# Eight gathers of a recommender's attention replaced by a one-hot product with the table

**Profile.** The page is one execution under the profiler, slowest core; times in us unless marked ns, Lnnn a source line. Parts: engine busy times, 40 slices in busy tenths (PEclk is TensorE's granted clock), DMA queues, the critical chain, the costliest instruction groups (busy, mean ns, idle before and its releaser), DMA issues.

```text
span 277.3 us, 1493 instructions; the slowest of 8 cores (276.3 to 277.3 us)
## 1 busy us (share of the span) xinstructions
PE 142.9 (52%) x415; PEld 61.2 (22%) x415; DVE 59.9 (22%) x181; ACT 48.2 (17%) x91; POOL 236.1 (85%) x344
## 2 busy tenths in 40 slices
PE   1013662646364562636454563636465372849684
PEld 1001221221212121221212121221322121323361
DVE  3100101202010101202010114255161136302462
ACT  1000101112010101111111105111210120122333
POOL 4989898989898988989898989898988989898950
PEclk9999997557575557575575555665555768686797
DMA  3210101001010101010101000010101010101120
GB/s 89 21 24 20 24 19 22 20 20 22 19 26 19 24 19 24 19 24 20 23 20 23 20 21 22 19 26 19 25 19 24 19 24 20 24 19 23 22 19 1
DMA packets 5761, 6.28 MB, mean 23 GB/s; under 512 B 2764, under 2 KB 2904, under 8 KB 5752
## 3 DMA queue, kind: packets, MB, share of 16 engines
q0 software_dynamic: 5440, 5.58, 10.0%
q1 hardware_dynamic: 312, 0.60, 0.9%
HBM read 6.17 MB, written 0.00 MB: 22 GB/s over the span
## 4 chain that ended last, share of the span: by engine, by line
POOL 84%; issue 10%; DMA 2%; PE 1%; DVE 0%; POOLq 0%; ACT 0%
POOL hist L268 55%; POOL idle L267 27%; POOL items L268 1%; POOL sparse_rows L268 1%; DMA sparse_rows<-sparse_table,idx 1%; DMA raw<-index 1%; POOLq L81 0%; PE ffn L326 0%; DVE low L656 0%; PE sums L337 0%; PE ffn L344 0%; PE turned L330 0%; PE early_bank L344 0%; ACT score L517 0%; PE ffn L346 0%
## 5 line engine op out<-in xcount | busy, mean ns | idle before, releaser
L268 POOL DMA_INDIRECT hist<-table,idx x160 | 152.5, 953 | 26.4 <-issue 26.4
L267 POOL MEMSET idle<- 128x384 uint8 x170 | 74.0, 435 | 3.6 <-DVE idx L534 3.5
L290 PE MATMUL turned<-packed,hist 128*128 128x128 f32 x80 | 22.0, 427 | 70.1 <-DMA hist<-table,idx 70.1
L296 PE MATMUL pre<-hist_t,w_hist 128*80 128x512 f32 (+1 forms) x42 | 39.5, 1042 | 10.9 <-ACT hist_t L437 10.9
L576 DVE TENSOR_TENSOR prod_t<-turned,item_t 128x512 f32<-128x512 f32 (+1 forms) x21 | 14.0, 666 | 142.9 <-ACT hist_t L437 142.9
L298 PE MATMUL pre<-prod_t,packed 128*80 128x512 f32 (+1 forms) x42 | 35.9, 957 | 0.0
L303 PE MATMUL mid<-hidden,packed 80*64 80x256 f32 (+1 forms) x84 | 17.2, 497 | 26.2 <-ACT hidden L440 26.2
L290 PEld LDWEIGHTS turned<-packed,hist 128*128 128x128 f32 x80 | 14.1, 213 | 73.2 <-DMA hist<-table,idx 73.2
L437 ACT COPY hist_t<-turned 128x512 f32<-128x512 f32 (+1 forms) x21 | 11.9, 566 | 102.7 <-PE turned L290 102.7
L440 ACT ACTIVATE hidden<-pre,half_b 80x512 f32<-80x512 f32 (+1 forms) x21 | 13.9, 664 | 83.6 <-DVE pre L582 83.6
L582 DVE TENSOR_TENSOR pre<-pre,item_part 80x512 f32<-80x512 f32 (+1 forms) x21 | 14.1, 670 | 57.6 <-PE pre L298 57.6
(11 more groups left out here) (122 smaller groups left out, 52.8 us busy)
## 6 DMA issues: line engine op xcount, KB each, us to landing
hist<-table,idx POOLq DMA_INDIRECT x160, 2.4
packed<-weights SPq DMA_DIRECT2D x1, 448.0 KB, 4.7
raw<-index SPq DMA_DIRECT2D x1, 127.5 KB, 2.6
sparse_rows<-sparse_table,idx POOLq DMA_INDIRECT x6
items<-table,idx POOLq DMA_INDIRECT x4, 3.4
y<-dense_t SPq DMA_DIRECT2D x2, 1.0 KB
dense_raw<-dense_t SPq DMA_DIRECT2D x1, 8.0 KB
x<-dense_t SPq DMA_DIRECT2D x1, 1.0 KB
```

What stands on the lines that cost most here:

```text
L267: nc.gpsimd.memset(idle[:, next(turn_of), :], 0)
L268: gp.indirect_dma_start(rows, None, source, bass.IndirectOffsetOnAxis(ap=column, axis=0)).then_inc(landed, 16)
L290: last = nc.tensor.transpose(turned[:, j * P:(j + 1) * P], hist[:, t, (first + j) * D:(first + j + 1) * D], ident)
L296: nc.tensor.matmul(pre1[0:A1, cols], w1_hist[:, :], hist_t[:, cols], start=True, stop=False)
```

**Starting point.**

| what | us |
|---|---|
| time, median of 3 | 279.4 (278.93 to 279.58) |
| the profiled execution: its own time | 279.1 |
| its span, first to last instruction, slowest core | 277.3 |
| GpSimd busy, 344 instructions | 236.1 (85%) |
| TensorE matmuls busy | 142.9 (52%) |
| VectorE busy | 59.9 (22%) |
| ScalarE busy | 48.2 (17%) |
| mean granted TensorE clock, slowest core | 0.681 |

**Task.**

```python
seq_embed = jnp.concatenate([emb_seq[i][seq_inputs[:, :, i]] for i in range(NB)], axis=-1)      # 40 x 128
item_embed = jnp.concatenate([emb_seq[i][item_inputs[:, i]] for i in range(NB)], axis=-1)
info = jnp.concatenate([q, seq_embed, q - seq_embed, q * seq_embed], axis=-1)                   # q: item, repeated
h = jax.nn.sigmoid(info @ att_W1 + att_b1)                                                      # 512 -> 80
h = jax.nn.sigmoid(h @ att_W2 + att_b2)                                                         # 80 -> 40
logits = jnp.where(mask, (h @ att_Wf + att_bf)[..., 0], NEG_INF)
att = jax.nn.softmax(logits, axis=-1)
user_info = jnp.einsum('bl,bld->bd', att, seq_embed)
info_all = jnp.concatenate([user_info, item_embed, other_info], axis=-1)
info_all = bn_gamma * (info_all - bn_mean) * jax.lax.rsqrt(bn_var + BN_EPS) + bn_beta
# then 328 -> 80 -> 40 -> 1 with prelu, prelu and sigmoid
```

**Patch.** Four history positions of tile 1 (28 to 31) are no longer gathered. Instead the whole of both tables is loaded into SBUF as pairs of rows, in 49 chunks of 128 pairs (seven pieces of seven chunks for each table, 458,752 bytes a piece, four pieces staged at a time). For each chunk VectorE compares the pair numbers of the 512 wanted rows with the chunk's, which gives a float32 one-hot matrix of 128 x 512 for each table, and TensorE multiplies the chunk by it and accumulates over the 49 chunks in two PSUM banks. At the end VectorE keeps the half of the pair that is wanted, and TensorE folds the two halves together with a matmul. The first four chunks stand ahead of step 0, and then each of steps 0 to 14 takes three. The four positions then go through the attention by functions of their own in steps 15 and 16, and their rows are turned back into the history buffer. The list of steps loses step (1, 28, 4), so 20 steps are left. The fill-in bfloat16 matmuls (keep_awake) begin after step 15 instead of at step 16 of the old list, with six more at step 16.

```diff
-        self.STEPS = [(0, 4 * g, 4) for g in range(10)] + [(1, 4 * g, 4) for g in range(9)] + [(1, 36, 2), (1, 38, 2)]
+        self.STEPS = [(0, 4 * g, 4) for g in range(10)] + [(1, 4 * g, 4) for g in range(7)] + [(1, 32, 4), (1, 36, 2), (1, 38, 2)]
+        self.GROWN = (28, 32)
...
+    PER_PIECE = 7
+    PIECES = CHUNKS // PER_PIECE
+    STAGED, HOTS = 4, 4
+    EARLY_CHUNKS, PER_STEP = 4, 3
-    A_STEP = 16
-    EARLY_TURN = COUNT - 3
+    GROWN_STEP = -(-(CHUNKS - EARLY_CHUNKS) // PER_STEP)
+    EARLY_TURN = GROWN_STEP + 2
-    PART_A, PART_B, LATE = (0, 24, A_STEP), (24, 36, COUNT - 2), (36, L)
+    PART_A, PART_B, LATE = (0, 24, GROWN_STEP + 1), (24, 36, COUNT - 2), (36, L)
+    def grown_in(step):
+        first = EARLY_CHUNKS + PER_STEP * step
+        return [c for c in range(first, first + PER_STEP) if c < CHUNKS]
...
@@ block.sync @@
+            def load_unit(u):
+                piece, n = divmod(u, NB)
+                k = piece % STAGED
+                if piece >= STAGED:
+                    sp.wait_ge(hot_used, (piece - STAGED + 1) * PER_PIECE)
+                sp.dma_start(staged[k][:, n, :, :], pairs[:, n, piece * PER_PIECE:(piece + 1) * PER_PIECE, :]).then_inc(unit_landed[k][n], 16)
             sp.dma_start(raw[:, :, :], index).then_inc(index_loaded, 16)
+            sp.dma_start(key_raw[:, :], key_index.broadcast_to([P, NB * GROWN_COLS])).then_inc(keys_loaded, 16)
+            for u in range(NB):
+                load_unit(u)
             sp.dma_start(packed[:, :], weights).then_inc(weights_loaded, 16)
+            for u in range(NB, STAGED * NB):
+                load_unit(u)
...
+            for u in range(STAGED * NB, PIECES * NB):
+                load_unit(u)
@@ block.tensor @@
+            def grow(c):
+                piece, at = divmod(c, PER_PIECE)
+                if at == 0:
+                    for n in range(NB):
+                        pe.wait_ge(unit_landed[piece % STAGED][n], 16 * (piece // STAGED + 1))
+                pe.wait_ge(hot_ready, c + 1)
+                for n in range(NB):
+                    last = nc.tensor.matmul(grown[n][:, 0:GROWN_COLS], staged[piece % STAGED][:, n, at, :],
+                                            hot[:, c % HOTS, n * GROWN_COLS:(n + 1) * GROWN_COLS],
+                                            start=(c == 0), stop=(c == CHUNKS - 1))
+                last.then_inc(hot_used, 1)
...
+            def grown_fold():
+                pe.wait_ge(picked_ready, 1)
+                for n in range(NB):
+                    last = nc.tensor.matmul(grown_turned[n * E:(n + 1) * E, :], fold, picked[:, n, :], start=True, stop=True)
+                last.then_inc(grown_folded, 1)
...
             for i in range(COUNT):
+                todo = grown_in(i)
                 if i <= EARLY_TURN:
                     turn(i)
+                for c in todo[0:1]:
+                    grow(c)
...
                 layer1(i)
...
+                for c in todo[1:2]:
+                    grow(c)
+                if i == GROWN_STEP:
+                    grown_fold()
+                if i == GROWN_STEP + 1:
+                    grown_layer2()
...
                 layer2(i)
+                for c in todo[2:]:
+                    grow(c)
                 keep_awake(i, 1)
...
+                if i == GROWN_STEP:
+                    grown_layer1()
+                if i == GROWN_STEP + 1:
+                    grown_logits()
+                    keep_awake(i, 6)
@@ block.scalar @@
+            act.wait_ge(pairs_ready, 1)
+            for n in range(NB):
+                last = nc.scalar.activation(rel[n], key_pair[:, n * GROWN_COLS:(n + 1) * GROWN_COLS], ACT.Identity, bias=lane_key)
@@ block.vector @@
+            def heat(c):
+                if c >= HOTS:
+                    dve.wait_ge(hot_used, c - HOTS + 1)
+                for n in range(NB):
+                    last = nc.vector.tensor_scalar(hot[:, c % HOTS, n * GROWN_COLS:(n + 1) * GROWN_COLS], rel[n], float(c), None, ALU.is_equal)
+                last.then_inc(hot_ready, 1)
...
+            dve.wait_ge(rel_ready, 1)
+            for c in range(0, EARLY_CHUNKS + PER_STEP):
+                heat(c)
...
+                ahead = grown_in(i + 1)
+                for c in ahead[0:-2]:
+                    heat(c)
...
                 add_item(i)
+                for c in ahead[-2:]:
+                    heat(c)
```

More of the change, by code:

```diff
@@ L37, in __init__ @@
         self.NX = l * nb + nb + ns
+        self.PAIRS_PER = -(-v // (2 * P))
+        self.VP = 2 * P * self.PAIRS_PER
         d = self.D
@@ L42, in __init__ @@
         self.AT, at = {}, 0
-        for name, width in (("ident", P), ("w1", 4 * a1), ("b1", 1), ("w2", HALF),
+        for name, width in (("ident", P), ("fold", e), ("lane_key", 1), ("upper", 1), ("w1", 4 * a1), ("b1", 1), ("w2", HALF),
                             ("b2", 1), ("wf", 2), ("bf", 1), ("fw1", 4 * h1), ("bn", 16), ("fa1", 1), ("fw2", h2), ("fa2", 1),
@@ L48, in __init__, with build @@
         self.WIDTH = at
-        self.STEPS = [(0, 4 * g, 4) for g in range(10)] + [(1, 4 * g, 4) for g in range(9)] + [(1, 36, 2), (1, 38, 2)]
-def build(nc, s, index, table, sparse_table, dense_t, weights, out):
+        self.STEPS = [(0, 4 * g, 4) for g in range(10)] + [(1, 4 * g, 4) for g in range(7)] + [(1, 32, 4), (1, 36, 2), (1, 38, 2)]
+        self.GROWN = (28, 32)
+def build(nc, s, index, key_index, table, sparse_table, dense_t, weights, out):
     L, NB, V, E, NS, ND, D, NX = s.L, s.NB, s.V, s.E, s.NS, s.ND, s.D, s.NX
@@ L60, in build @@
     SEQ, SPARSE = NB, NB + L * NB
-    AWAKE_COLS = 4 * P
+    PAIR = 2 * E
+    CHUNKS = s.PAIRS_PER
+    PER_PIECE = 7
+    PIECES = CHUNKS // PER_PIECE
+    STAGED, HOTS = 4, 4
+    GROWN_SIZE = s.GROWN[1] - s.GROWN[0]
+    GROWN_COLS = GROWN_SIZE * P
+    EARLY_CHUNKS, PER_STEP = 4, 3
+    GATHERED = TILES * NX - NB * GROWN_SIZE
     PAUSE = 384
-    A_STEP = 16
-    EARLY_TURN = COUNT - 3
+    GROWN_STEP = -(-(CHUNKS - EARLY_CHUNKS) // PER_STEP)
+    EARLY_TURN = GROWN_STEP + 2
     FIRST_1 = [i for i, st in enumerate(STEPS) if st[0] == 1][0]
-    PART_A, PART_B, LATE = (0, 24, A_STEP), (24, 36, COUNT - 2), (36, L)
+    PART_A, PART_B, LATE = (0, 24, GROWN_STEP + 1), (24, 36, COUNT - 2), (36, L)
     LATE_SIZE = LATE[1] - LATE[0]
@@ L73, in build @@
     BIAS_ROW = E + ND
-    assert TILES == 2 and NB == 2 and D == P
-    assert STEPS[A_STEP][1] == PART_A[1] and STEPS[COUNT - 2][1] == PART_B[1]
+    assert TILES == 2 and NB == 2 and CHUNKS % PER_PIECE == 0 and D == P and PAIR == P and GROWN_SIZE == 4
+    assert STEPS[GROWN_STEP + 1][1] == PART_A[1] and STEPS[COUNT - 2][1] == PART_B[1]
+    def grown_in(step):
+        first = EARLY_CHUNKS + PER_STEP * step
+        return [c for c in range(first, first + PER_STEP) if c < CHUNKS]
     table_rows = table.rearrange("n v e -> (n v) e")
@@ L95, in build @@
         kept = sb("kept", [P, TILES, L], I32)
+        key_raw = sb("key_raw", [P, NB * GROWN_COLS], I32)
+        key_wrap = sb("key_wrap", [P, NB * GROWN_COLS])
+        key_pair = sb("key_pair", [P, NB * GROWN_COLS], I32)
         hist = sb("hist", [P, TILES, L * D])
@@ L98, in build @@
         sparse_rows = sb("sparse_rows", [P, TILES, NS * E])
-        idle = sb("idle", [P, TILES * NX, PAUSE], mybir.dt.uint8)
-        awake = sb("awake", [P, AWAKE_COLS], BF16)
+        staged = [sb(f"staged{k}", [P, NB, PER_PIECE, PAIR]) for k in range(STAGED)]
+        hot = sb("hot", [P, HOTS, NB * GROWN_COLS])
+        idle = sb("idle", [P, GATHERED, PAUSE], mybir.dt.uint8)
+        awake = sb("awake", [P, GROWN_COLS], BF16)
+        picked = sb("picked", [P, NB, GROWN_COLS])
         packed = sb("packed", [P, s.WIDTH])
@@ L108, in weight_of @@
             return packed[0:rows, first:end]
-        ident = weight_of("ident")
+        ident, fold, lane_key, upper = (weight_of(n) for n in ("ident", "fold", "lane_key", "upper"))
         w1 = weight_of("w1").rearrange("p (c n) -> p c n", c=4)
@@ L143, in build @@
         hidden2 = sb("hidden2", [P, N // 2])
+        grown_hist_t = sb("grown_hist_t", [P, GROWN_COLS])
+        grown_prod_t = sb("grown_prod_t", [P, GROWN_COLS])
+        grown_hidden1 = sb("grown_hidden1", [A1, GROWN_COLS])
+        grown_hidden2 = sb("grown_hidden2", [P, GROWN_COLS // 2])
         logit = sb("logit", [P, TILES, L])
@@ L167, in build @@
         turned, pre1, mid, sums, ffn, spare = (ps(n) for n in ("turned", "pre1", "mid", "sums", "ffn", "spare"))
-        late_bank, early_bank = ps("late_bank"), ps("early_bank")
+        grown = [ps(f"grown{n}") for n in range(NB)]
         early = sums
+        rel = [bank[:, 0:GROWN_COLS] for bank in (ffn, spare)]
         pre2 = mid[:, 0:N // 2]
         logits = mid[:, N // 2:N // 2 + TILES * L].rearrange("p (t l) -> p t l", t=TILES)
+        grown_turned, grown_pre = grown
         extra_sum = turned[:, 0:P]
         sparse_out = [(spare[:, 0:P], spare[0:E, P:2 * P]), (turned[:, P:2 * P], mid[0:E, 0:P])]
```

(130 more changed lines are left out.)

**Effect.** New time over old: 0.9597, so faster.

The changed kernel took 268.05 us (median of 4, 267.73 to 268.36) beside 279.46 us for the kernel before on the same chips. The ratio is 0.9597, with a 95% interval of 0.9586 to 0.9608, so the change saves 11.4 us.

What follows compares the result with a forecast made beforehand. GpSimd's unbroken row of 170 gathers was taken to set the time: 279.4 - 12.4 = 267.0 us, plus 0.3 us for disturbance at the start, gave 267.3 us, with 266.0 to 273.0 us for 8 times in 10.

Steps and rivals of the forecast that it cites:

- the eight gathers: GpSimd's row of gathers: eight fewer, each 1.55 us with pause memset, transfer and issue, 12.4 us less.
- The product is hidden: TensorE and VectorE mid-kernel: the added matmuls and compares fit into free time in steps of 12.4 us.
- The compares: VectorE in each step: six compares of about 0.69 us, 4.1 us more, which fits.
- A step of TensorE: TensorE in each step: six product matmuls 7.1 us, own work perhaps 4.5 us, so 11.6 us fit.
- The clock: TensorE mid-kernel: the added work itself was expected to keep the clock up, from a mean granted 0.62.
- the rival: TensorE stays at the low clock, a step needs 18.2 us, ending near 329 us; chance of slower 0.10.
- The loads: Table loads at the start: touch only early landings, not GpSimd's rhythm.
- the 0.3 us for small disturbance of GpSimd at the start: Start of GpSimd's row: an allowance of 0.3 us added to the 267.0 us sum.
- The end: After the last gather: form kept, last gather (267.06 us) and work after its landing (270.44 us) both 12.4 us earlier.

**Why the prediction held, and which term was off.**

**The main cause.** The change is faster because GpSimd, which works without a gap from its first gather to its last, has eight gathers less to issue. Put back beside everything else that the change adds, the eight gathers cost 280.51 - 268.05 = 12.5 us, the whole gain and 1 us more. They were forecast at 8 x 1.55 = 12.4 us, which held: in the run without the preparation of the keys the stretch from the first gather to the last was 12.38 us shorter than in the kernel before.

**The product is hidden.** I expected 98 large float32 matmuls and as many compares to fit into the free time of TensorE and VectorE. They did: with 1 of 49 chunks left the kernel took 268.55 us, not less than the 268.05 us of the whole product. The compares took 0.68 us where 0.69 was forecast. A step of TensorE was forecast at 11.6 of 12.4 us, 7.1 us of it for the six matmuls of the product at 1.18 us each and 4.5 us for the step's own work. TensorE was busy for 9.9 us in a step. In one step that was looked at, the product took 7.0 us, but not as forecast: four matmuls took some 0.9 us each, and the first two 1.7 to 1.8 us each, at a granted clock of 0.50. The room came from the step's own work, which took 3.3 us and not 4.5.

**The clock.** I expected the added work to keep TensorE's clock up, without a row that showed it, and this carried the forecast: the rival, a TensorE at the low clock, was put near 329 us. The granted clock in mid-kernel rose from 0.62, between 1.2 and 2.4 GHz, to 0.91; with one chunk left it was 0.60 again, and with the product doubled, where TensorE never waits, 1.00. So it follows the load. These are means: within the step that was looked at, the clock was at 0.50 from 101.3 to 104.7 us, after TensorE had waited for 2.71 us for the gathers.

The Trainium skill says in "TensorE: Matmul & The Clock Gate", section "What's actually happening", that "the default state is throttled, and activity releases the throttle". By that rule a step with more work has a faster TensorE, and the trace agrees: 0.62 to 0.91 to 1.00 as the work grew.

**The loads.** I expected the table loads to touch only early landings. The four item gathers landed in 7.3 us (median) where they had landed in 3.4, and TensorE's first matmul came at 12.16 us and not at 5.94. Step 0 felt it: its first matmuls began at 24.9 to 29.0 us on the eight cores, and at 23.8 to 24.4 us before. This did not reach the end: with the same loads and without the preparation of the keys step 0 began at 24.6 to 28.6 us, and the kernel took 266.56 us.

**The term that was mis-sized** is the 0.3 us for small disturbance of GpSimd at the start. It measured 1.3 us in the row of gathers, which shrank by 11.12 us and not by 12.4, and 1.5 us in the time of the kernel: without VectorE's five operations on the 128 x 1024 keys it took 266.56 us. While they ran, pause memsets took up to 0.96 us in place of 0.44 and gathers up to 1.59 us in place of 0.95. The table loads are not the cause: with nearly none of them the stretched instructions stayed, and with all of them but no key preparation they were gone. This term alone, 1.2 us too small, would have put the time near 268.5 us; it came at 268.05 us, as the rest of the sum, 279.46 - 12.4 = 267.06 us, was 0.5 us above the 266.56 us that the kernel took without this disturbance. So a part of the nearness is luck. Where the 0.5 us come from was not tried; the tail was 0.2 us shorter there than in the kernel before, 7.3 and 7.5 us in the mean.

The Trainium skill states in "SBUF — State Buffer", section "SBUF: two separate sides", that VectorE and GpSimd share one pair of SBUF ports under an exclusive lock, that VectorE takes it in an operation with a two-port performance mode, and that GpSimd then cannot write the descriptors of its own DMAs. The trace agrees: the gather that began at 8.50 us ended at 10.09 us, 0.12 us after VectorE's operation from SBUF to SBUF had ended at 9.97. On every core the longest stretched gather ended so, 0.12 to 0.13 us after the end of a VectorE operation on the keys. It also fits that the 98 compares, which read PSUM, left GpSimd alone: from 20 to 240 us its gathers had a mean of 953 ns (951 before, on the same core) and its memsets 435 ns (435 before). Which of the five operations takes how much was not tried. The second of them, the sum of two inputs, is not like the others for a memset: on core 0 one that ran from 7.04 to 7.48 us, wholly beside it, took its usual 0.44 us.

**The end.** It was forecast to keep its form, with the last gather and the work after its landing both 12.4 us earlier. In the mean of the eight cores the gathers' stretch shrank by 11.1 us, and the tail behind the last gather went from 7.5 to 7.7 us. The form changed on the slowest core: its chain of waits had run through GpSimd's last gather at 267.06 us, and now it leaves GpSimd at 246.82 us and goes through TensorE's work for the last history positions. So at the very end it is TensorE that is waited for, and its clock counts there: on a core with a tail of 9.0 us the granted clock was 0.50 from 251 to 257.8 us, and on one with a tail of 7.0 us it was 1.00 from 254 us. That the clock makes this difference was not tried by a run. Whether the change has a part in the 0.2 us stays open.

**What to carry to other kernels.**

Where one engine works without a gap, as GpSimd did here, the gain of a change is the work taken off that engine, and work put on other engines is free until one of them fills the period: here the product could not have been twice as large. TensorE's rate is not a constant in such a sum: with the added work the kernel's own matmuls became shorter too, so check both rates and what the time would be at either. Look for what the new work does to the bounding engine itself: five large VectorE operations between SBUF operands beside GpSimd's gathers cost 1.5 us here, and 98 compares that read PSUM cost nothing. A smaller preparation, or one that reads PSUM, is what to try next; neither was tried here.

**What the runs showed of the hardware.**

- VectorE's operations on the keys, 128 x 1024 elements from SBUF to SBUF with one input, stretched GpSimd's instructions: a memset of 0.44 us took 0.85 to 0.98 us, and a gather of 0.95 us took up to 1.59 us. VectorE was stretched too: the operation that makes the pair numbers took 1.07 us on the five cores where a pause memset ran beside it, and 0.69 us on the three where none did. The first gather took 1.17 us even without the key preparation.
- A float32 matmul of 128 x 128 by 512 columns took 1.79 us at a granted clock of 0.50, and 0.86 us in unbroken work at a granted clock of 1.00.
- In the kernel before, the records of the slowest core show a granted clock of 1.00 for its first 40 us, and those of all cores show it from 23 to 30 us, though the layer matmul of 512 columns took 1.99 to 2.00 us there, as long as later at 0.50. In the start of that trace a granted clock of 1.00 is no sign of the high rate.
- 6.4 MB of table loads to each of the eight cores beside the gathers left GpSimd's rhythm as it was.
